# Low parts of the last three one-hot tables, computed two chunks at a time

### Which function is being tuned?

```python
e = jnp.stack([tbl_0[ids[:, 0]], ..., tbl_25[ids[:, 25]]], axis=1)        # 512 x 26 x 128, f32
combined = jnp.concatenate([dense[:, None, :], e], axis=1)                 # 512 x 27 x 128
inter = jnp.einsum('bfd,bgd->bfg', combined, combined)[:, iu0, iu1]        # upper triangle, 351 pairs
h = jnp.concatenate([dense, inter, dense], axis=1)
h = jnp.maximum(h @ W_top1 + b_top1, 0.0)                                  # 607 -> 512
h = jnp.maximum(h @ W_top2 + b_top2, 0.0)                                  # 512 -> 256
y = h @ W_top3                                                             # 256 -> 1
```

### What was edited?

For the tables with index 7, 8 and 9 in the order of the lookups (each of 10 chunks, 8 of them with a one-hot by VectorE), `pieces` covers two chunks instead of one. VectorE then does one 256-wide subtraction and after it the two one-hots. The last piece, of the two chunks with a one-hot by ScalarE, is as before. A wait of TensorE for the last piece is written by the count of all pieces of the table, which is the same count in the other tables.

```diff
+COARSE_FROM = 7
...
         def pieces(q):
-            return [(n, n + 1) for n in range(dve_chunks(q))] + [(dve_chunks(q), chunks(q))]
+            step = 2 if q >= COARSE_FROM else 1
+            own = range(0, dve_chunks(q), step)
+            return [(n, min(n + step, dve_chunks(q))) for n in own] + [(dve_chunks(q), chunks(q))]
...
                         if k == dve_chunks(q):
-                            pe.wait_ge(lo_ready, pieces_before(q) + k + 1)
+                            pe.wait_ge(lo_ready, pieces_before(q + 1))
...
             for q in range(1, NQ):
                 for piece in range(len(pieces(q))):
                     split_lo(q, piece)
-                    make_hot(q, piece, min(piece + 1, dve_chunks(q)))
+                    first, end = pieces(q)[piece]
+                    make_hot(q, first, min(end, dve_chunks(q)))
```

### What did one profiled run look like?

How to read it: one execution, slowest core, us unless ns; L and a number is a source line. 1 busy time by engine, 2 the same in 40 slices (tenths; PEclk the granted TensorE clock), 3 DMA queues, 4 the chain that set the end, 5 groups by cost and what they waited for, 6 DMA issues and landing times.

```text
span 105.9 us, 3592 instructions
## 1 busy us (share of the span) xinstructions
PE 99.7 (94%) x1529; PEld 79.7 (75%) x1529; DVE 76.7 (72%) x228; ACT 57.4 (54%) x84; POOL 64.0 (60%) x71
## 2 busy tenths in 40 slices
PE   4979999999999999999999789999999999999992
PEld 4956457756686888786867588899788979997990
DVE  4097999999999999999980057999896970147111
ACT  4076798999999999999806220111521047102120
POOL 2777777777777777777777777777777710000000
PEclk9999999999999999999999999999999999999999
DMA  1699999676573999512112222222212210000000
GB/s 35 210 332 357 398 380 327 173 267 210 161 274 71 326 348 263 162 50 59 50 50 50 56 63 65 56 51 56 56 50 56 63 42 0 6 6 0 6 0 1
DMA packets 6350, 13.73 MB, mean 130 GB/s; under 512 B 1886, under 2 KB 3038, under 8 KB 6334
## 3 DMA queue, kind: packets, MB, share of 16 engines
q1 hardware_dynamic: 4286, 9.30, 26.0%
q0 software_dynamic: 2048, 4.20, 14.3%
HBM read 13.49 MB, written 0.00 MB: 127 GB/s over the span
## 4 chain that ended last, share of the span: by engine, by line
PE 84%; DMA 6%; DVE 3%; issue 2%; SPq 2%; ACT 1%
PE work_ps L270 21%; PE work_ps L271 18%; PE gram_ps L301 12%; PE work_ps L337 10%; PE work_ps L350 7%; DMA table<-tbl 6%; PE rows_ps L283 6%; PE work_ps L328 4%; PE work_ps L312 2%; PE work_ps L357 2%; DVE gram L531 1%; ACT table_hi L412 1%; SPq L202 1%; SPq L191 1%; PE work_ps L363 1%
## 5 line engine op out<-in xcount | busy, mean ns | idle before, releaser
L239 POOL DMA_INDIRECT rows<-tbl,ids_sb x64 | 63.3, 988 | 20.5 <-issue 19.2
L521 DVE TENSOR_SCALAR hot<-hot_ids_sb,row_no 128x512 fp32r<-128x512 int16 x73 | 36.4, 500 | 2.6 <-DMA hot_ids_sb<-hot_ids 2.6
L270 PE MATMUL work_ps<-hot,table_hi 128*128 128x512 f32 x73 | 31.8, 436 | 0.8 <-DVE table_lo L511 0.7
L271 PE MATMUL work_ps<-hot,table_lo 128*128 128x512 f32 x73 | 28.8, 394 | 0.0
L511 DVE TENSOR_TENSOR table_lo<-table,table_hi 128x128 fp32r<-128x128 f32 (+1 forms) x83 | 23.1, 288 | 0.8 <-ACT table_hi L412 0.7
L270 PEld LDWEIGHTS work_ps<-hot,table_hi 128*128 128x128 f32 x73 | 13.7, 187 | 11.4 <-DVE hot L521 7.6
L412 ACT CAST table_hi<-table 128x1280 fp32r<-128x1280 f32 (+2 forms) x11 | 11.7, 1064 | 6.0 <-DMA table<-tbl 5.9
L271 PEld LDWEIGHTS work_ps<-hot,table_lo 128*128 128x128 f32 x73 | 13.8, 189 | 1.5
L301 PE MATMUL gram_ps<-feat 128*32 128x26 f32 x1024 | 13.2, 194 | 1.6 <-issue 1.1
L301 PEld LDWEIGHTS gram_ps<-feat 128*32 128x32 f32 x1024 | 11.1, 109 | 4.0 <-issue 2.7
L453 ACT COPY feat<-rows_ps 128x512 f32<-128x512 f32 x14 | 10.0, 722 | 6.6 <-PE rows_ps L283 6.5
(11 more groups left out here) (36 smaller groups left out, 82.3 us busy)
## 6 DMA issues: line engine op xcount, KB each, us to landing
table<-tbl SPq DMA_DIRECT2D x5, 640.0 KB, 4.0
table<-tbl SPq DMA_DIRECT2D x4, 512.0 KB, 8.1
rows<-tbl,ids_sb POOLq DMA_INDIRECT x64, 3.6
hot_ids_sb<-hot_ids SPq DMA_DIRECT2D x1, 768.0 KB, 10.2
w1p<-w_pairs SPq DMA_DIRECT2D x1, 702.0 KB
table<-tbl SPq DMA_DIRECT2D x2, 256.0 KB, 4.3
w1d<-w_dense SPq DMA_DIRECT2D x1, 512.0 KB
w_sb<-w SPq DMA_DIRECT2D x1, 512.0 KB, 8.6
```

Of the source, the lines that this page charges most:

```text
L239: nc.gpsimd.indirect_dma_start(rows[:, t, c - GATHER0, :], None, tables[f - 1], bass.IndirectOffsetOnAxis(ap=ids_sb[:, t, f - 1:f], axis=0 ...
L270: nc.tensor.matmul(hot_ps[:, q % 4, :], table_hi[:, q % HI_RING, k, :], moving, start=k == 0, stop=False)
L271: nc.tensor.matmul(hot_ps[:, q % 4, :], table_lo[:, q % LO_RING, k, :], moving, start=False, stop=k == chunks(q) - 1).then_inc(hot_used, 1)
L521: nc.vector.tensor_scalar(hot[:, n % HOT_RING, :], hot_ids_sb[:, q, :], row_no[:, counts.index(chunks(q)), k:k + 1], None, ALU.is_equal).t ...
```

### How fast was the old version?

| | us |
|---|---|
| median of 3 runs (107.8 to 109.68) | 107.91 |
| profiled execution, its own time | 107.77 |
| span of the profiled execution | 105.9 |
| TensorE busy in the span | 99.7 (94%) |
| VectorE busy | 76.7 (72%) |
| GpSimd busy | 64.0 (60%) |
| ScalarE busy | 57.4 (54%) |
| VectorE busy from 20 to 40 us | 20.00 |
| VectorE busy from 40 to 56 us | 15.09 |

### What was predicted before the run?

The prediction took TensorE to bound the kernel, with VectorE's saving counting only as far as TensorE waits: 3 x 0.21, about 0.6 us, so 107.91 - 0.6 = 107.3 us, range 106.9 to 108.0.

### Did it help?

The edit cost 1.3% of the run time.

The changed kernel takes 109.17 us in the median of four executions (109.02 to 109.33), the kernel before 107.85 in the same session: ratio 1.0129, 95% interval 1.0086 to 1.0173. It is slower, by about 1.3 us. The profiled execution took 109.02 us with a span of 107.2, and TensorE was granted its full clock, 1.00, throughout.

The account below looks back on a forecast made before the run.

Parts of the forecast that it names:

- the gain in the tables: Three changed tables: TensorE regains its wait of about 0.21 us a table, 3 x 0.21, about 0.6 us.
- waiting for the eighth chunk: End of a table: TensorE overtakes VectorE and waits for the eighth chunk's one-hot, about 0.21 us a table.
- VectorE's work on a pair of chunks: Changed tables: one 256-wide subtraction (0.33 us) replaces two single ones (0.21 each), saving 0.09 us a pair, about 1.1 in all.
- The loss that the forecast thought possible: Changed tables: each pair's first one-hot comes 0.12 us later; with TensorE right behind, 107.91 + 0.36, about 108.3 us.
- what follows the tables hangs on TensorE and should move up with it: After the tables: the rest follows TensorE and moves up by its gain, 107.91 - 0.6 = 107.3 us.
- come at GpSimd's own pace and could hold back part of the gain: Late in the kernel: the rows gathered last keep GpSimd's pace and could hold back part of the gain; no size given.

### Why was the prediction wrong?

**The main cause.** The forecast was 107.3 us, 0.6 less than before the change; 109.17 us was measured, 1.3 more than before it. The kernel became slower because the new order of VectorE's work holds up the gathers on GpSimd by 2.43 us in three tables, more than they had to spare. The last gather was issued at 87.11 us instead of 84.32 (0.36 of these 2.79 us are older than the three tables), its rows took 2.53 us to land, and TensorE waited 0.87 us for them. With four early gathers left out, so that all later ones came earlier, the changed kernel took 107.34 us, 0.42% less than the kernel before (interval 0.07 to 0.78%), while the kernel before did not change by the same cut (107.56 us, ratio 0.9992). Without the late rows the loss of 1.3% is gone. That a gain is left is less sure: 107.34 against 107.56 us, both without the four gathers, is within the scatter.

**What was right: the gain in the tables.** The forecast was that TensorE would stop waiting for the eighth chunk and win 0.6 us. It did stop, and won 0.77 us: three tables took 15.08 us, 5.03 each, where they took 15.85. In the two traces without the four early gathers the gain was 0.47 (15.08 against 15.55). VectorE's work on a pair of chunks, forecast 0.09 us shorter, took 1.13 us where it had taken 1.20 to 1.27. The loss that the forecast thought possible, TensorE standing 0.12 us longer behind the first one-hot of each pair, did not come.

**The step that failed: "what follows the tables hangs on TensorE and should move up with it".** With it went the sentence that the gathers "come at GpSimd's own pace and could hold back part of the gain". Their pace is not their own. In these traces it depends on the order of VectorE's operations (0.94 to 1.10 us a gather before, 1.12 to 1.66 after), and the change altered that order. The forecast put no price on it and let it eat at most a part of the gain. It took the gain and 1.3 us more.

**What the order does.** Before, a subtraction stood between any two compares of VectorE; after, two compares follow each other directly. The kernel before with nothing changed but this order, all its subtractions still single, took 109.97 us, with gathers of up to 2.08 us and the last one issued at 87.26. So the wider subtraction, which is what the change is about, is not needed for the loss. That it is the compares that stand against the gathers is supported by the durations. In the kernel before, gathers took 0.94 to 1.10 us and some compares 0.55 instead of 0.47; both gave a little. With compares in pairs no compare was lengthened (472 ns in the mean from 40 to 54 us, 503 before) and a gather took up to 1.66 us, 0.72 more than its undisturbed 0.94; two compares in a row occupy 0.80 us from start to start. In these traces the waiting falls on GpSimd. All four traces with compares in pairs have gathers of 1.65 us or more; the two with a small operation between the compares have none over 1.27. That nothing else on VectorE holds a gather up is not shown: in the changed kernel without its last two gathers, one gather of 2.45 us lasted until 54.44 us, 1.75 us past the last compare, while a subtraction and an addition followed on VectorE until 53.62.

The Trainium skill, page "SBUF — State Buffer", section "Who interferes with whom", has a rule that fits: VectorE and GpSimd share a pair of memory ports, and when VectorE works in one of its two-port modes, whichever of the two issues first holds the pair for its whole instruction and the other is blocked. The traces agree as far as they go (1.65 against 0.94 us for a gather, 0.65 against 0.47 for a compare in the kernel with a small operation put in). That it is this port, and no other thing the two share, and that the compares run in such a mode, no run here shows.

**How the loss reaches the end.** Not by one wait alone. In the kernel before, TensorE took up the last rows at 88.50 us; gathers late in the changed kernel landed 2.5 us after their issue, so by an estimate the last rows were there at 84.32 + 2.5 = 86.8, 1.7 us ahead. A lateness of 2.8 us passes that by about 1.1, and TensorE took them up 1.19 us later. But cutting only the last two gathers brought the changed kernel to 108.25 us and not below the kernel before: in the longest of its executions VectorE waited 1.65 us for another gathered group near 65 us, behind the gather of 2.45 us. It took earlier gathers at both places to be rid of the loss.

**What stays open.** Putting a small subtraction between the two compares let the gathers keep their pace in one profiled execution (most of them 0.94 us, 107.96 us in all), yet the median was 109.41. With four gathers left out it still scattered from 107.27 to 110.23 us, and in the profiled one VectorE's compares were lengthened to 0.65 us, the three tables to 17.13. Breaking up the pairs, then, can shift the wait back to VectorE. What decides it in an execution is not settled, so the small operation is no remedy on this evidence.

### What carries over to other kernels?

An engine "at its own pace" has to be checked for what sets that pace: when its operations have two durations in the trace (0.95 and 1.09 us here) and another engine's too (0.47 and 0.55), they may be waiting for each other, and reordering one can move the other. Before shortening work on one engine, look up how much time the engines beside it have to spare at every place where their results are awaited (1.7 us here), and price a change of order against that. A saving in instructions can cost more by the gaps that it removes than it brings: here 0.77 us were won in the tables and the gathers came 2.43 us later.

### What did the hardware show that was not expected?

Two VectorE compares of 128x512 in direct succession, 0.87 us together, went with gathers on GpSimd of up to 1.66 us instead of 0.94 to 1.10, and of up to 2.08 us in the kernel with single subtractions in pairs, while VectorE's compares took 0.47 us in the mean. With a 128x32 subtraction between them, the same two engines ran in one execution with gathers of mostly 0.94 us (1.27 at most) and compares of 0.47, and in another, without four early gathers, with gathers of 1.08 to 1.23 us and compares of up to 0.65.
